# An attention block on eight cores: the last steps reordered (last exponential, stores, PSUM banks of the last pairs, last relus)

## The chip, the cores and the metric

The kernel runs on all 8 cores of one Trainium2 chip. Each core handles one eighth of the batch and no core talks to another. The metric is device time in microseconds of the slowest core. On each core TensorE (PE), VectorE (DVE), ScalarE (ACT), GpSimd (POOL) and SyncE (SP) work through their own instruction streams in program order; semaphores written by hand order them against each other.

## The reference

An attention block with a residual projection and a relu; 512 sequences of 64 tokens, width 128, 8 heads of 32, all in fp32.

```python
B, N, D = (512, 64, 128)
H, ATT = (8, 32)
SCALE = ATT ** (-0.5)
Q = jnp.einsum('bnd,hdk->bhnk', x, W_Q)
K = jnp.einsum('bnd,hdk->bhnk', x, W_K)
V = jnp.einsum('bnd,hdk->bhnk', x, W_V)
scores = jnp.einsum('bhnk,bhmk->bhnm', Q, K) * SCALE
attn = jax.nn.softmax(scores, axis=-1)
ctx = jnp.einsum('bhnm,bhmk->bhnk', attn, V)
ctx = ctx.transpose(0, 2, 1, 3).reshape(x.shape[0], x.shape[1], H * ATT)
res = x @ W_res
return jax.nn.relu(ctx + res)
```

## The kernel before

A core has 4096 tokens, cut into 32 tiles of 128 and 16 pairs of tiles (pairs 0 to 15; `LAST` is 15). fp32 operands are split into a rounded part (`x_hi`, `w_hi`) and a rest (`x_lo`, `w_lo`), and every projection is three matmuls (L304).

The work is a hand-made pipeline over steps s = 0 to 16; each engine has a `step(s)` of its own. For a pair q:

- PE projects keys and queries (two pairs at a time, into `kq_banks`); ACT copies them to SBUF.
- PE makes the scores (L360) in two halves, `first_scores` and `second_scores`, into `score_banks`.
- DVE takes the row maxima (`maxima`, L603), subtracts them (`shift`, L612 or L618) and, for pairs 0 to 13, turns 32 by 32 blocks (`turn_blocks`, L627). For these pairs ACT takes the exponential (`exp`, L524), and 16 DMAs for every two pairs move the blocks into place (`move_blocks`, L188): 8 issued by SP, 8 by POOL. Pairs 14 and 15 are turned by PE instead (`transpose`, L403), and ACT takes the exponential straight out of PSUM (`exp_turned_by_pe`, L530).
- PE projects values and residual together (`project_vr`) into `vr_banks`; pair 14 goes to `kq_banks`. ACT's `copy_vr` copies them out: four copies of values (L511) into a ring of 4 buffers `v_blocks`, one of the residual (L515). The copy of pair q waits until pair q - 4 has been attended, because it overwrites that pair's buffer, and until the residual of pair q - 5 has been added. At its end it raises `vr_copied`. The last pair's residual stays in PSUM.
- PE's `attend(q)` (L426) multiplies probabilities and values, five steps behind the scores; DVE divides by the sums (`context`: L632, L638), POOL adds the residual (`add_residual`, L269), ACT applies the relu (`finish`, L539), SP stores (L198). For the last pair DVE does all of this by itself, tile by tile (L646, L651, L661, L667).

There are four PSUM tensors of two banks each: `kq_banks`, `score_banks`, `vr_banks`, `ctx_banks`. Near the end they are used twice: `turn_psum` says where PE turns pairs 14 and 15, `ctx_of` where the sums of pairs 13 and 15 go. PE's order at the end is:

- step 14: attend 9, scores 14, project_vr 13, project_vr 14
- step 15: first scores of 15, attend 10, project_vr 15, attend 11, second scores of 15, transposes of 14
- step 16: attend 12, transposes of 15, attend 13, attend 14, attend 15

ACT's order is: step 14: copy_vr 12, exponential of 13, relu of 8; step 15: copy_vr 13, copy_vr 14, relu of 9, copy_vr 15, exponential of 14; then relu of 10, exponential of 15, relus of 11 to 14. These are program orders: an instruction that waits holds up everything behind it on its engine.

Of the kernel before, what the change touches and what calls it, by code (L numbers as in the profile page):

```python
# [7 lines left out]
def build_attention_program(nc: bass.Bass, x_t: bass.AP, w_t: bass.AP, out: bass.AP):  # L8
# [10 lines left out]
    ALU = mybir.AluOpType  # L19
# [32 lines left out]
    with ctx:  # L52
# [101 lines left out]

        def vr_psum(q):

            return (kq_banks if q == LAST - 1 else vr_banks)[:, :].rearrange("p (u n) -> p u n", u=2)

        def turn_psum(q):

            return {LAST - 1: kq_banks, LAST: score_banks}[q]

        def ctx_of(q):
            banks = {LAST - 2: kq_banks, LAST: score_banks}.get(q, ctx_banks)
            return banks[:, :].rearrange("p (u n) -> p u n", u=2)[:, :, 0:H * (ATT + 1)].rearrange(
                "p u (h e) -> p u h e", h=H)

# [24 lines left out]
        @block.sync  # L192
        def _(sp):
            def store(first, tiles, done, count):
                i, u = first // GT % O_RING, first % GT
                rows = out[first * TILE:(first + tiles) * TILE, :].rearrange("(t p) f -> p t f", p=TILE)
                sp.wait_ge(done, count)
                sp.dma_start(rows, out_sb[i][:, u:u + tiles, :]).then_inc(stored[i], 16)  # L198

            def step(s):  # L200
                if s % 2 == 0 and s - 1 in DMA_PAIRS:
                    sp.wait_ge(exped, s)
                    move_blocks(sp, (s - 1) // 2, SP_BLOCKS, moved)
                for q in CTX_PAIRS.get(s, []):
                    if q < LAST:
                        store(2 * q, 2, finished, q + 1)

            sp.dma_start(w_in[:, 0:F], w_t[:, 0:F]).then_inc(w_loaded[0], 16)
            sp.dma_start(w_in[:, F:2 * F], w_t[:, F:2 * F]).then_inc(w_loaded[1], 16)
            for i in range(1, len(X_LOADS)):  # L210
                a, b = X_LOADS[i]
                sp.dma_start(x_in[:, a:b], x_t[:, a:b]).then_inc(x_loaded[i], 16)
                if i == 2:
                    sp.dma_start(w_in[:, 2 * F:], w_t[:, 2 * F:]).then_inc(w_loaded[2], 16)
            for s in range(STEPS):
                step(s)
            store(TILES - 2, 1, last_finished, 1)

            groups = TILES // GT
            for i in range(O_RING):  # L220
                stores = 2 * len(range(i, groups, O_RING)) + (1 if (groups - 1) % O_RING == i else 0)
                sp.wait_ge(stored[i], 16 * stores)

        @block.gpsimd
        def _(pool):
# [44 lines left out]
                                        context_sb[q % C_RING][:, :, :], ALU.add).then_inc(added, 1)  # L270

            def step(s):
                for q in CTX_PAIRS.get(s, []):
                    if q < LAST:
                        add_residual(q)
                if s % 2 == 0 and s - 1 in DMA_PAIRS:
                    pool.wait_ge(exped, s)
                    move_blocks(pool, (s - 1) // 2, POOL_BLOCKS, pool_moved)
                if s == 0:
                    rest_x(4)  # L280
                if s + 5 < PAIRS:
                    rest_x(s + 5)
# [13 lines left out]
        def _(pe):  # L296
# [81 lines left out]
            def project_vr(q):  # L378
                if q == 0:

                    pe.wait_ge(vr_weights_split, 1)
                    pe.wait_ge(queries_copied, 2)
                elif q == LAST - 1:
                    pe.wait_ge(queries_copied, query_copies(LAST))
                elif q == LAST:
                    pe.wait_ge(vr_copied, q - 1)
                else:
                    pe.wait_ge(vr_copied, q)
# [47 lines left out]
            def step(s):  # L436
# [21 lines left out]
                    transpose(LAST - 1)  # L458
                else:
                    attend(LAST - 3)  # L460
                    transpose(LAST)
                    for q in (LAST - 2, LAST - 1, LAST):
                        attend(q)

            pe.wait_ge(zeros_set, 1)
            keep_busy(8)
# [8 lines left out]
        def _(act):  # L475
# [60 lines left out]
            def finish(q):  # L536
                o = out_sb[q // 2 % O_RING][:, q % 2 * 2:q % 2 * 2 + 2, :]
                act.wait_ge(added, q + 1)
                nc.scalar.activation(o, o, ACT.Relu).then_inc(finished, 1)  # L539

            def step(s):
                if s >= 2:
                    copy_vr(s - 2)
                if s == LAST:
                    copy_vr(LAST - 1)
                    for q in CTX_PAIRS[s - 1]:
                        finish(q)
                    copy_vr(LAST)
                if s - 1 in DMA_PAIRS:
                    exp(s - 1)  # L550
                elif s == LAST:
                    exp_turned_by_pe(s - 1)
# [8 lines left out]
            a, b = X_LOADS[0]  # L561
            act.dma_start(x_in[:, a:b], x_t[:, a:b]).then_inc(x_loaded[0], 16)
            round_x(0)
            copy_queries(0)
            round_x(1)
            round_x(2)
            round_x(3)
            copy_keys(1)
# [5 lines left out]
            exp_turned_by_pe(LAST)  # L574
            for q in (LAST - 4, LAST - 3, LAST - 2, LAST - 1):
                finish(q)
            act.wait_ge(last_finished, 2)
            act.dma_start(out[(TILES - 1) * TILE:, :],
                          out_sb[LAST // 2 % O_RING][:, GT - 1, :]).then_inc(stored[LAST // 2 % O_RING], 16)
# [2 lines left out]
        def _(dve):  # L582
# [78 lines left out]
                nc.vector.tensor_tensor(out_sb[g % O_RING][:, 2 + u, :], vr_psum(LAST)[:, u, F:2 * F],  # L661
                                        context_sb[LAST % C_RING][:, u, :], ALU.add).then_inc(last_added, 1)

            def finish_last(u):
                o = out_sb[LAST // 2 % O_RING][:, 2 + u, :]
                dve.wait_ge(last_added, u + 1)
                nc.vector.tensor_scalar(o, o, 0.0, None, ALU.max).then_inc(last_finished, 1)  # L667

            def round_x(q):
                dve.wait_ge(x_loaded[x_load_of(q)], 16)  # L670
                nc.vector.tensor_copy(x_hi[:, columns(q)], x_in[:, columns(q)]).then_inc(more_x_rounded, 1)  # L671
# [26 lines left out]
            for u in range(2):  # L698
                invert_last(u)
                scale_last(u)  # L700
                add_last(u)
                finish_last(u)


# [24 lines left out]
```

## Time and profile before

| | us |
|---|---|
| median of 2 runs | 107.88 (107.53 to 108.23) |
| profiled execution | 107.76 |
| its span on the slowest core (core 4) | 105.9 |
| spans of the 8 cores | 103.1 to 105.9 |
| PE busy on core 4 | 93.9 (89%) |
| DVE, ACT, POOL busy | 81.2, 75.5, 65.0 |

A span runs from the first to the last instruction of a core. The 107.76 is the whole execution, so 1.86 us lie around the span. Times in rows are microseconds from the span's start. In a timeline row stand: start, duration, engine, line, operation, what it writes and reads, the count of merged instructions, and in brackets the idle time of the engine before it and what ended that. SPq, ACTq and POOLq are the DMA issues of these engines. "issue" means that the profile shows nothing that the engine waited for.

### The profile page before, as it was taken

The page shows a single profiled execution, that of the slowest core. Times are in us where ns is not written, and L with a number is a line of the kernel's source. Part 1 is how long each engine was busy: PE and PEld are TensorE (multiplying, and loading weights), DVE is VectorE, ACT ScalarE, POOL GpSimd, SP SyncE. Part 2 cuts the span into 40 slices and gives each one's busy share as a digit, 9 for nine tenths or more (in the row PEclk, how much of TensorE's full clock was granted, in tenths as well). Part 3 has the DMA queues.
Part 4 walks back from the last instruction along what each step waited for, and adds up shares of the span by engine and source line. Part 5 has one row for each costly group of instructions (what it writes and reads, how often), then busy time and mean ns, then how long its engine had stood idle before and what let it go on. Part 6 is the DMA issues. An engine that isn't in the chain of part 4 may idle for free.

```text
span 105.9 us, 4995 instructions; the slowest of 8 cores (103.1 to 105.9 us)
## 1 busy us (share of the span) xinstructions
PE 93.9 (89%) x2219; PEld 73.0 (69%) x2219; DVE 81.2 (77%) x103; ACT 75.5 (71%) x134; POOL 65.0 (61%) x106
## 2 busy tenths in 40 slices
PE   5999699799999999999999999999999999987500
PEld 2367577677787878787878777777787877776500
DVE  1433999998989898989898989888889843681960
ACT  4121655979898688888888888888897986967220
POOL 7002797769249939972898189906970596524710
PEclk9999999999999999999999999999999999999997
DMA  1788410027306611845086318730775067433453
GB/s 43 220 222 262 190 59 0 6 55 233 115 0 171 202 36 22 276 142 166 12 250 202 103 55 244 229 125 9 224 224 153 6 193 228 125 98 123 145 183 114
DMA packets 10021, 14.48 MB, mean 137 GB/s; under 512 B 2192, under 2 KB 6800, under 8 KB 9872
## 3 DMA queue, kind: packets, MB, share of 16 engines
q1 hardware_dynamic: 7920, 10.23, 30.4%
q0 software_dynamic: 1792, 3.67, 12.7%
q8 instruction: 17, 0.28, 1.1%
q10 hardware_dynamic: 288, 0.26, 0.7%
q14 instruction: 4, 0.03, 0.1%
HBM read 2.62 MB, written 4.19 MB: 64 GB/s over the span
## 4 chain that ended last, share of the span: by engine, by line
PE 79%; DVE 15%; issue 2%; ACT 1%
PE kq_banks L304 21%; PE score_banks L360 19%; PE vr_banks L304 18%; PE ctx_banks L426 13%; PE ctx_banks L434 4%; DVE row_max L603 3%; DVE x_hi L671 3%; DVE shifted L612 2%; PE kq_banks L426 1%; DVE turned L627 1%; DVE shifted L618 1%; PE score_banks L403 1%; PE score_banks L426 1%; DVE out_sb L661 1%; DVE context_sb L651 1%
## 5 line engine op out<-in xcount | busy, mean ns | idle before, releaser
L188 POOL DMA_DIRECT2D probs_t<-probs x56 | 27.8, 503 | 2.4 <-ACT probs L524 2.4
L269 POOL TENSOR_TENSOR out_sb<-res_sb,context_sb 128x512 f32<-128x512 f32 x15 | 19.3, 1288 | 15.3 <-DVE context_sb L638 15.3
L511 ACT ACTIVATE v_blocks<-vr_banks 64x256 f32<-64x256 f32 x60 | 23.0, 384 | 5.2 <-PE vr_banks L304 4.7
L603 DVE TENSOR_REDUCE row_max<-score_banks 128x16 f32<-128x1024 f32 x16 | 19.6, 1223 | 7.9 <-PE score_banks L360 7.9
L360 PE MATMUL score_banks<-kT,qT 32*64 32x64 f32 x1024 | 22.3, 223 | 2.1 <-DVE shifted L612 0.5
L360 PEld LDWEIGHTS score_banks<-kT,qT 32*64 32x64 f32 x1024 | 17.9, 132 | 7.5 <-PE score_banks L360 3.4
L252 POOL TENSOR_TENSOR x_lo<-x_in,x_hi 128x256 fp32r<-128x256 f32 x15 | 10.9, 732 | 17.0 <-DVE x_hi L671 9.3
L627 DVE STREAM_TRANSPOSE turned<-shifted 128x1024 f32<-128x1024 f32 x14 | 17.4, 1245 | 0.5
L612 DVE TENSOR_TENSOR shifted<-score_banks,row_max 128x1024 f32<-128x1024 f32 x14 | 17.1, 1224 | 0.5
L426 PEld LDWEIGHTS ctx_banks<-v_blocks,probs_t 128*32 128x32 f32 (+1 forms) x864 | 13.7, 111 | 4.4 <-issue 3.9
L426 PE MATMUL ctx_banks<-v_blocks,probs_t 128*32 128x66 f32 (+1 forms) x864 | 15.9, 222 | 0.2 <-ACT v_blocks L511 0.2
L304 PE MATMUL kq_banks<-x_hi,w_lo 128*128 128x512 f32 (+1 forms) x32 | 14.1, 442 | 0.9 <-POOL x_lo L252 0.9
L524 ACT ACTIVATE probs<-turned 128x1024 f32<-128x1024 f32 x14 | 14.7, 1051 | 0.0
L304 PE MATMUL kq_banks<-x_lo,w_hi 128*128 128x512 f32 (+1 forms) x32 | 12.4, 388 | 0.0
L304 PE MATMUL kq_banks<-x_hi,w_hi 128*128 128x512 f32 (+1 forms) x32 | 12.2, 383 | 0.0
L304 PE MATMUL vr_banks<-w_lo,x_hi 128*128 128x512 f32 x30 | 11.9, 397 | 0.0
L304 PE MATMUL vr_banks<-w_hi,x_lo 128*128 128x512 f32 x30 | 11.7, 390 | 0.0
L539 ACT ACTIVATE out_sb<-out_sb 128x512 f32<-128x512 f32 x15 | 9.4, 625 | 3.2 <-POOL out_sb L269 3.2
L304 PE MATMUL vr_banks<-w_hi,x_hi 128*128 128x512 f32 x30 | 11.7, 389 | 0.0
L489 ACT ACTIVATE kT<-kq_banks 128x1024 f32<-128x1024 f32 x7 | 7.2, 1026 | 4.1 <-PE kq_banks L304 4.1
L638 DVE TENSOR_TENSOR context_sb<-ctx_banks,inv_sum 128x512 f32<-128x512 f32 x14 | 9.7, 692 | 0.5
L493 ACT ACTIVATE qT<-kq_banks 128x1024 f32<-128x1024 f32 x7 | 7.2, 1027 | 3.6 <-PE kq_banks L304 3.6
(62 smaller groups left out, 104.2 us busy)
## 6 DMA issues: line engine op xcount, KB each, us to landing
out<-out_sb SPq DMA_DIRECT2D x15, 256.0 KB, 2.4
probs_t<-probs SPq DMA_DIRECT2D x56, 64.0 KB
probs_t<-probs POOLq DMA_DIRECT2D x56, 64.0 KB
x_in<-x_t SPq DMA_DIRECT2D x1, 1024.0 KB, 12.0
x_in<-x_t SPq DMA_DIRECT2D x1, 512.0 KB, 9.3
w_in<-w_t SPq DMA_DIRECT2D x2, 128.0 KB, 3.1
x_in<-x_t SPq DMA_DIRECT2D x1, 256.0 KB, 8.4
w_in<-w_t SPq DMA_DIRECT2D x1, 256.0 KB, 8.6
```

The costliest lines, as they stand in the source:

```text
L188: eng.dma_start(probs_t[g % P_RING][to:to + BLOCK, n, :, :, :].rearrange("p u hp k -> p (u hp k)"), probs[g % 2][BLOCK * n:BLOCK * n + BLO ...
L252: nc.gpsimd.tensor_tensor(x_lo[:, c], x_in[:, c], x_hi[:, c].bitcast(fp32), ALU.subtract).then_inc(x_split, 1)
L269: nc.gpsimd.tensor_tensor(out_sb[i][:, u, :], res_sb[q % R_RING][:, :, :], context_sb[q % C_RING][:, :, :], ALU.add).then_inc(added, 1)
L304: last = nc.tensor.matmul(psum, stationary, moving, start=(n == 0), stop=(n == 2))
L360: last = nc.tensor.matmul(score[j][N * b:N * b + N, u, 2 * c + i, :], qT[q // 2 % 2][rows, c, tok], kT[q // 2 % 2][rows, c, tok], start=Tr ...
L426: last = nc.tensor.matmul(ctx_of(q)[to, u].rearrange("p (j hp) e -> p j hp e", j=2)[:, :, hp, :], stationary, v_blocks[q % V_RING][:, u, n ...
L511: last = nc.scalar.activation(v_blocks[q % V_RING][64 * j:64 * j + 64, :, b, :, j, 0:ATT], v[:, :, j, :, :], ACT.Copy)
L524: nc.scalar.activation(probs[q // 2 % 2][:, :, u, :].rearrange("p c u k -> p c (u k)"), turned[q % 2][:, :, :], ACT.Exp, scale=SCALE).then ...
L603: nc.vector.tensor_reduce(out=row_max[q % 2][:, :], in_=score_banks[:, :].rearrange("p (h k) -> p h k", k=N), axis=AX.X, op=ALU.max).then_ ...
L612: last = nc.vector.tensor_tensor(shifted[q % 2][:, :].rearrange("p (kh h k) -> p h kh k", kh=2, h=2 * H), score_banks[:, :].rearrange("p ( ...
L627: nc.vector.transpose(turned[q % 2][:, :, :].rearrange("p c q -> p (c q)"), shifted[q % 2][:, :]).then_inc(turns_made, 1)
L638: nc.vector.tensor_tensor(context_sb[q % C_RING][:, :, :].rearrange("p u (h k) -> p u h k", h=H), ctx_of(q)[:, :, :, 0:ATT], inv_sum[q % 2 ...
```

## The change

It touches the order of instructions and which PSUM banks the last pairs use; the arithmetic stays.

- ACT, step 14: the exponential of pair 13 stands ahead of `copy_vr(12)` instead of behind it.
- SP: a step's store stands one step later, so behind the block moves of an even step. POOL, step 14: the block moves stand ahead of `add_residual(9)`.
- Banks: `project_vr(13)` goes to `kq_banks`, `project_vr(14)` to `vr_banks`, `project_vr(15)` to `kq_banks`. Pair 14 is turned in `vr_banks`, and the sum of pair 13 goes to `vr_banks`. The waits follow: pair 13 waits for the last query copy, pair 14 for `vr_copied` of 13 (the copy of pair 12), pair 15 for `vr_copied` of 15 (the copy of pair 14; before it was 14, the copy of pair 13).
- PE, step 16: attend 12, attend 13, transposes of 15, attend 14, attend 15.
- ACT, step 15: `copy_vr(15)` stands ahead of the relu of pair 9.
- The relus of the last two tiles move from DVE (L667) to ACT, behind the relu of pair 14.
- ACT, start: `round_x(1)` stands ahead of `copy_queries(0)`.

```diff
--- before.py
+++ after.py
@@ -154,14 +154,14 @@
 
         def vr_psum(q):
 
-            return (kq_banks if q == LAST - 1 else vr_banks)[:, :].rearrange("p (u n) -> p u n", u=2)
+            return (kq_banks if q in (LAST - 2, LAST) else vr_banks)[:, :].rearrange("p (u n) -> p u n", u=2)
 
         def turn_psum(q):
 
-            return {LAST - 1: kq_banks, LAST: score_banks}[q]
+            return {LAST - 1: vr_banks, LAST: score_banks}[q]
 
         def ctx_of(q):
-            banks = {LAST - 2: kq_banks, LAST: score_banks}.get(q, ctx_banks)
+            banks = {LAST - 2: vr_banks, LAST: score_banks}.get(q, ctx_banks)
             return banks[:, :].rearrange("p (u n) -> p u n", u=2)[:, :, 0:H * (ATT + 1)].rearrange(
                 "p u (h e) -> p u h e", h=H)
 
@@ -201,9 +201,8 @@
                 if s % 2 == 0 and s - 1 in DMA_PAIRS:
                     sp.wait_ge(exped, s)
                     move_blocks(sp, (s - 1) // 2, SP_BLOCKS, moved)
-                for q in CTX_PAIRS.get(s, []):
-                    if q < LAST:
-                        store(2 * q, 2, finished, q + 1)
+                for q in CTX_PAIRS.get(s - 1, []):
+                    store(2 * q, 2, finished, q + 1)
 
             sp.dma_start(w_in[:, 0:F], w_t[:, 0:F]).then_inc(w_loaded[0], 16)
             sp.dma_start(w_in[:, F:2 * F], w_t[:, F:2 * F]).then_inc(w_loaded[1], 16)
@@ -214,6 +213,9 @@
                     sp.dma_start(w_in[:, 2 * F:], w_t[:, 2 * F:]).then_inc(w_loaded[2], 16)
             for s in range(STEPS):
                 step(s)
+            for q in CTX_PAIRS[LAST + 1]:
+                if q < LAST:
+                    store(2 * q, 2, finished, q + 1)
             store(TILES - 2, 1, last_finished, 1)
 
             groups = TILES // GT
@@ -270,10 +272,14 @@
                                         context_sb[q % C_RING][:, :, :], ALU.add).then_inc(added, 1)
 
             def step(s):
+                if s == LAST - 1:
+
+                    pool.wait_ge(exped, s)
+                    move_blocks(pool, (s - 1) // 2, POOL_BLOCKS, pool_moved)
                 for q in CTX_PAIRS.get(s, []):
                     if q < LAST:
                         add_residual(q)
-                if s % 2 == 0 and s - 1 in DMA_PAIRS:
+                if s % 2 == 0 and s - 1 in DMA_PAIRS and s < LAST - 1:
                     pool.wait_ge(exped, s)
                     move_blocks(pool, (s - 1) // 2, POOL_BLOCKS, pool_moved)
                 if s == 0:
@@ -380,9 +386,9 @@
 
                     pe.wait_ge(vr_weights_split, 1)
                     pe.wait_ge(queries_copied, 2)
+                elif q == LAST - 2:
+                    pe.wait_ge(queries_copied, query_copies(LAST))
                 elif q == LAST - 1:
-                    pe.wait_ge(queries_copied, query_copies(LAST))
-                elif q == LAST:
                     pe.wait_ge(vr_copied, q - 1)
                 else:
                     pe.wait_ge(vr_copied, q)
@@ -458,9 +464,10 @@
                     transpose(LAST - 1)
                 else:
                     attend(LAST - 3)
+                    attend(LAST - 2)
                     transpose(LAST)
-                    for q in (LAST - 2, LAST - 1, LAST):
-                        attend(q)
+                    attend(LAST - 1)
+                    attend(LAST)
 
             pe.wait_ge(zeros_set, 1)
             keep_busy(8)
@@ -538,15 +545,23 @@
                 act.wait_ge(added, q + 1)
                 nc.scalar.activation(o, o, ACT.Relu).then_inc(finished, 1)
 
+            def finish_last(u):
+                o = out_sb[LAST // 2 % O_RING][:, 2 + u, :]
+                act.wait_ge(last_added, u + 1)
+                nc.scalar.activation(o, o, ACT.Relu).then_inc(last_finished, 1)
+
             def step(s):
+                if s == LAST - 1:
+
+                    exp(s - 1)
                 if s >= 2:
                     copy_vr(s - 2)
                 if s == LAST:
                     copy_vr(LAST - 1)
+                    copy_vr(LAST)
                     for q in CTX_PAIRS[s - 1]:
                         finish(q)
-                    copy_vr(LAST)
-                if s - 1 in DMA_PAIRS:
+                if s - 1 in DMA_PAIRS and s < LAST - 1:
                     exp(s - 1)
                 elif s == LAST:
                     exp_turned_by_pe(s - 1)
@@ -561,8 +576,8 @@
             a, b = X_LOADS[0]
             act.dma_start(x_in[:, a:b], x_t[:, a:b]).then_inc(x_loaded[0], 16)
             round_x(0)
+            round_x(1)
             copy_queries(0)
-            round_x(1)
             round_x(2)
             round_x(3)
             copy_keys(1)
@@ -574,6 +589,8 @@
             exp_turned_by_pe(LAST)
             for q in (LAST - 4, LAST - 3, LAST - 2, LAST - 1):
                 finish(q)
+            for u in range(2):
+                finish_last(u)
             act.wait_ge(last_finished, 2)
             act.dma_start(out[(TILES - 1) * TILE:, :],
                           out_sb[LAST // 2 % O_RING][:, GT - 1, :]).then_inc(stored[LAST // 2 % O_RING], 16)
@@ -661,11 +678,6 @@
                 nc.vector.tensor_tensor(out_sb[g % O_RING][:, 2 + u, :], vr_psum(LAST)[:, u, F:2 * F],
                                         context_sb[LAST % C_RING][:, u, :], ALU.add).then_inc(last_added, 1)
 
-            def finish_last(u):
-                o = out_sb[LAST // 2 % O_RING][:, 2 + u, :]
-                dve.wait_ge(last_added, u + 1)
-                nc.vector.tensor_scalar(o, o, 0.0, None, ALU.max).then_inc(last_finished, 1)
-
             def round_x(q):
                 dve.wait_ge(x_loaded[x_load_of(q)], 16)
                 nc.vector.tensor_copy(x_hi[:, columns(q)], x_in[:, columns(q)]).then_inc(more_x_rounded, 1)
@@ -699,7 +711,6 @@
                 invert_last(u)
                 scale_last(u)
                 add_last(u)
-                finish_last(u)
 
 
 def kernel(r_x, L0_rec_W_Q, L0_rec_W_K, L0_rec_W_V, L0_rec_W_res):
```

## Rows read from the trace of the kernel before

**Rows 1.** The page's first line, and PE in the stretch of full steps (windows view).

```profile
span 105.9 us, 4995 instructions; the slowest of 8 cores (103.1 to 105.9 us)
...
core 4: us, PE busy (x) PEld busy (x) DVE busy (x) ACT busy (x) POOL busy (x), PEclk, DMA share, GB/s
40.00:82.00 42.00, 41.37 (x1068) 32.96 (x1059) 37.22 (x43) 35.69 (x62) 29.32 (x45) 1.00 0.51 154
```

**Rows 2.** Chain that ended last, its tail: start, duration, what, count of instructions.

```profile
88.15 1.58 PE vr_banks L304 x6
89.73 1.11 PE ctx_banks L426 x64
...
93.01 1.24 DVE shifted L618
...
94.30 1.09 PE score_banks L403 x8
...
95.97 0.69 issue
96.65 0.78 PE kq_banks L426 x38
...
102.27 0.29 DVE out_sb L667
```

**Rows 3.** Timeline of ACT, steps 14 to 16, core 4.

```profile
83.15 1.05 ACT L524 ACTIVATE probs<-turned 128x1024 f32<-128x1024 f32 x1
...
88.26 1.57 ACT L511 ACTIVATE v_blocks<-kq_banks 64x256 f32<-64x256 f32 x4 [0.94 <-issue]
89.85 0.60 ACT L515 ACTIVATE res_sb<-kq_banks 128x512 f32<-128x512 f32 x1
90.34 0.62 ACT L539 ACTIVATE out_sb<-out_sb 128x512 f32<-128x512 f32 x1
90.91 1.57 ACT L511 ACTIVATE v_blocks<-vr_banks 64x256 f32<-64x256 f32 x4
92.50 1.09 ACT L530 ACTIVATE probs_t<-kq_banks 128x512 f32<-128x512 f32 x2
```

**Rows 4.** Timeline of PE: first projection of pair 14; attend 12, core 4.

```profile
84.94 0.39 PE L304 MATMUL kq_banks<-w_lo,x_hi 128*128 128x512 f32 x1
...
92.72 1.14 PE L426 MATMUL ctx_banks<-v_blocks,probs_t 128*32 128x66 f32 x64 [0.18 <-ACT v_blocks L511]
```

**Rows 5.** Timeline of DVE: turning pair 13; the last four steps, core 4.

```profile
80.68 1.25 DVE L627 STREAM_TRANSPOSE turned<-shifted 128x1024 f32<-128x1024 f32 x1
...
98.57 0.26 DVE L632 RECIPROCAL inv_sum<-ctx_banks 128x16 f32<-128x16 f32 x1
98.87 0.69 DVE L638 TENSOR_TENSOR context_sb<-ctx_banks,inv_sum 128x512 f32<-128x512 f32 x1
...
100.62 0.58 DVE L667 TENSOR_SCALAR out_sb<-out_sb 128x256 f32<-128x256 f32 x1
101.12 0.20 DVE L646 RECIPROCAL inv_sum<-score_banks 128x8 f32<-128x8 f32 x1
```

**Rows 6.** Timelines of POOL (two rows) and SP (one), core 4.

```profile
84.49 3.93 POOL L188 DMA_DIRECT2D probs_t<-probs  x8
...
98.55 2.50 POOL L269 TENSOR_TENSOR out_sb<-res_sb,context_sb 128x512 f32<-128x512 f32 x2 [2.00 <-DVE context_sb L638]
...
85.17 6.01 SPq L188 DMA_DIRECT2D probs_t<-probs  x8
```

**Rows 7.** The same stall inside attend 13 on core 2; the queue of instruction fetches.

```profile
95.79 0.78 PE L426 MATMUL kq_banks<-v_blocks,probs_t 128*32 128x66 f32 x38 [1.50 <-issue]
...
q8 instruction: 17, 0.28, 1.1%
```

**Rows 8.** Timelines of the start: ACT and DVE of core 4, then DVE of core 1.

```profile
7.90 0.41 ACT L497 ACTIVATE x_hi<-x_in 128x256 fp32r<-128x256 f32 x1
10.67 0.73 ACT L497 ACTIVATE x_hi<-x_in 128x256 fp32r<-128x256 f32 x2 [2.36 <-DMA x_in<-x_t]
...
13.29 3.34 DVE L671 CAST x_hi<-x_in 128x256 fp32r<-128x256 f32 x2
...
12.84 1.33 DVE L671 CAST x_hi<-x_in 128x256 fp32r<-128x256 f32 x2
```

## The prediction

> **What bounds the kernel now.** I read first the stretch of full steps, then the chain of waits from its end backwards, then one engine after the other in the timeline of the end.
>
> In the full steps PE is busy 41.37 of 42.00 us at the full granted clock, 2.4 GHz [rows 1]. PE sets the pace there, and nothing that is merely sooner or later on SP, POOL or ACT can gain in that stretch as long as no new wait reaches PE. So the start and the end decide.
>
> In the end the chain runs over PE's projection of pair 15 (88.15), attend 11 (89.73), the second scores of 15, the row maxima and the shift of pair 15 on DVE (ended 94.25), the transposes of 15 (94.30), attend 13 with a gap of 0.69 in it that the profile calls issue, attends 14 and 15, and DVE's work on the last pair up to 102.56 [rows 2]. The reader should see that PE's projection of pair 15 stands on this chain: what is late there makes the score maxima of the last pair late, and everything behind them.
>
> Two gaps are not what they are named. ACT's idle 0.94 ahead of copy_vr(14) has no releaser [rows 3]; by the code the copy waits until pair 10 is attended, and attend 10 ends at 88.15 where the chain's projection starts [rows 2], 0.11 before ACT does. And PE's 0.18 ahead of attend 12 is put down to a value copy of a later pair [rows 4]; by the code it waits for the block moves of pairs 12 and 13, whose last DMA SP had issued at 91.18 [rows 6].
>
> **The change, part by part.**
>
> Exponential of 13 first. DVE has turned pair 13 at 81.93 [rows 5], so the exponential runs about 81.95 to 83.00 instead of 83.15 to 84.20, and copy_vr(12) behind it. A value and residual copy takes 90.45 - 88.26 = 2.19 [rows 3], so it ends at about 85.14. The projection of pair 14 now writes to vr_banks and has to wait for that: 85.16 instead of 84.94 [rows 4], **+0.2** on PE. The value copy of 12 and behind it the relu of 8 wait for the exponential; nobody else needs them. On SP the 8 moves start at the exponential's end, with no store ahead of them, so some 2.1 us sooner than 85.17 and they end at about 89.1 instead of 91.18; POOL's 8 start 1.45 sooner, at 83.04 instead of 84.49, and hold add 9 back until 83.04 + 3.93 = 87.0, so it ends at 88.3 (1.25 each) [rows 6]. That is just level with attend 10's end (88.35 now), which copy_vr(14) needs anyway; 0.1 later would be 0.1 more. The earlier landing takes away the 0.18 ahead of attend 12 [rows 4], but behind attend 12 (92.72 + 1.14 = 93.86) PE waited another 0.44 for the shift that ended at 94.25 [rows 2], so it gains nothing.
>
> Stores behind moves. In the full steps the moves start sooner by about a store's issue and a relu, and the stores a step later. The attends use the blocks five steps on, and a buffer of out_sb is refilled three groups later: nothing, either way, since PE has no wait there [rows 1].
>
> The banks of pairs 13 to 15. Here the change adds a wait. The projection of pair 15 now waits until copy_vr(14) is done, not copy_vr(13). copy_vr(14) cannot start before attend 10 has ended, and attend 10 stands right ahead of the projection on PE. So PE stands still for the whole copy: attend 10 ends at 88.15 + 0.2 = 88.35, the copy runs from 88.46 to 90.65, the projection starts at 90.67 instead of 88.15: **+2.5**. Behind it on PE are queued attend 11, the second scores of 15 and the transposes of 14; DVE waits for the scores, ACT for attend 11. The shift of 15 ends at 94.25 + 2.5 = 96.75, attend 11 at 93.35.
>
> The order at the end. attend 13 now comes ahead of the transposes of 15. Its sum goes to vr_banks, where pair 14 was turned, so it waits for the exponential of 14. On ACT: copy_vr(15) from 90.91 + 2.5 = 93.41 to 95.00 (before: 90.91 to 92.50), then the relu of 9, now behind it, a slot of 0.57 (90.34 to 90.91), then the exponential, 1.09, to 96.66 [rows 3]. attend 13 runs from 96.70 to 97.77 (64 matmuls as attend 12, about 1.07), and the transposes start at 97.77 instead of 94.30: +3.47. For that, attend 13 and its gap no longer stand behind them: before, 95.39 to 97.43 [rows 2], **-2.04**. The sums on DVE that began at 98.57 [rows 5] begin at 100.00: +1.43.
>
> The last relus. DVE's first relu held the next tile from 100.62 to 101.12 [rows 5], 0.50, and the second stood at the very end, 0.29 to 102.56 [rows 2]. Without them DVE's last add, which ended when the last relu began at 102.27, ends at 102.27 + 1.43 - 0.50 = 103.20. On ACT the relus stand behind the relu of 14: that waits for POOL's add, which now starts with the scaled sums of 14 (before, 98.87 + 0.69 = 99.56 [rows 5]; now 100.99) and takes 1.25 [rows 6], so 102.25, plus 0.62 gives 102.9, then the first half relu. The trace has no relu of 128x256 on ACT; two copies of that shape took 0.73 [rows 8], and the 128x512 relu took 0.62 [rows 3]. I take 0.4, between 0.37 and 0.62, for the last one: 103.2 + 0.4 = 103.6 against 102.56, **+1.05** in all so far. The Trainium skill, "ScalarE: Activation LUTs", Rules for kernel authors, has relu on VectorE and not on ScalarE. By that the move costs: left on DVE, the relus would take 0.50 and 0.29 as before and end at 103.20 + 0.50 + 0.29 = 103.99, so the rows say that here, with POOL's add beside it, ACT is sooner by about 0.4.
>
> The gap in attend 13. PE stops after the 26th of 64 matmuls on core 4 (0.69) and on core 2 at the same matmul (1.50) [rows 2, 7], with nothing that released it; instructions reach PE by a queue of their own, 17 packets of together 0.28 MB [rows 7]. I read it as instructions arriving late. As many PE instructions as before stand ahead of it, so the spot now falls some 35 matmuls into attend 13, about 97.3. If instructions then come as late after PE as before, **+0.69** is back on the path, because the transposes of 15 now stand behind attend 13. Bounds: nothing, if PE's wait of 2.3 us lets the fetch catch up; 1.9, if it is delivered as long after the second scores of 15 as before (90.84 to 96.65, 5.8 us [rows 2]; now from 93.35, so 99.2 against 97.3). I take 0.69, the row's own. The Trainium skill, "Runtime: NRT & Kernel Launch", Instruction fetch mechanics, has the sequencer fetch 16 KiB blocks over its own queue, at a cost that is mostly hidden. The rows agree with the queue (0.28 MB in 17 packets), but not with hidden; by the rule the time would be 0.69 less, 108.8.
>
> The start. round_x(1) ahead of copy_queries(0): pair 1's x was there when ACT came to it at 7.90, with no wait [rows 8]. PE takes up pair 1 only after the scores of pair 0, and POOL's next rests wait for the x of pairs 2 and 3 (ACT waited 2.36 for that load). Nothing; if x comes later than the queries, up to 0.5 of delay, hidden by DVE's casts of 3.34 behind it.
>
> The sum: 1.05 + 0.69 = 1.74 on the profiled execution's 107.76 gives **109.5**. That execution lies 0.1 under the median of 107.88, less than the two runs differ (107.53 to 108.23), so I don't correct for it.
>
> **Rivals.**
>
> A longer stop for instructions. It decides from about 1.2 us on. For it: core 2 stopped 1.50 in the same place; the code after the new wait runs as fast as before, so the fetch gets no more time than before. Against: the moves are off the DMA queues by then. With 1.5 to 1.9 the time is 110.3 to 110.7, slower by over 2%.
>
> copy_vr(14) is not held by attend 10. The profile names no releaser for its 0.94 [rows 3]. Were it something that the change takes away, it would run 0.8 sooner, and the time would be 108.7. Against: the code's wait and the 0.11 between the two.
>
> Not slower: the start gains. Core 4's two casts of pairs 4 and 5 took 3.34, core 1's 1.33 [rows 8], while POOL was working beside them. If the sooner rest of pair 1 let POOL be done before the casts, up to 2.0 would come back: 107.5. It decides only above 1.74. Against: POOL's queue waits there for a load that the change leaves where it was.
>
> That the end is bound by the landing of the moves, so that the sooner exponential shows, is a fourth: attend 12's 0.18 speaks for it, the 0.44 that PE then waited for the shift against it. It would gain no more than 0.18 of the sum, 109.3, inside the forecast.
>
> **How the numbers follow.** The forecast, 108.8 to 110.0 (the stop between 0 and 1.2), has 0.60; the longer stop 0.22; the copy that starts sooner 0.10; the gain at the start 0.05; 0.03 is left for what I don't see, to either side. The range 108.2 to 110.7 holds the first two and about half of the third. About 2% is what a measurement of this kernel can tell from no change: 105.7 to 110.0. Slower by over 2% are the longer stop and the forecast's upper edge, 0.27; faster by over 2% is left 0.02; within 2% the rest, 0.71.
>
> **What would show it.** PE idle for about 2.3 us between attend 10 and the projection of pair 15, released by ACT's residual copy of pair 14; the shift of pair 15 ended 2.5 later; attend 13 ahead of the transposes of 15, started by ACT's exponential; a gap without a releaser inside it; no L667 row, and two 128x256 relus as ACT's last. The prediction is wrong if PE does not stand still ahead of pair 15's projection, or if the gap is far from 0.69.

## The result: slower, and the profile after

| | before | after |
|---|---|---|
| median, same chip, us | 107.96 (10 runs, 107.35 to 108.69) | 111.17 (13 runs, 109.70 to 112.02) |
| ratio after / before | | 1.026, 95% interval 1.021 to 1.032 |
| profiled execution, us | 107.76 | 111.62 |
| spans of the 8 cores, us | 103.1 to 105.9 | 105.8 to 109.9 |

The ratio leaves out runs in which one die was disturbed more than the other; as the kernel itself lowers the granted clock of some of its cores in nearly every run, in those kept too (the lowest core of each has 0.953 to 0.975), part of what is left out may be its own doing. The forecast of 109.5 (108.2 to 110.7) was too low.

Four cores of the changed kernel: span and mean granted clock. Cores 0, 1, 2 and 6, not shown, stand at 0.979 to 0.992.

```profile
core 3: 107.5 us, clock 0.992
core 4: 109.5 us, clock 0.953
core 5: 109.9 us, clock 0.966
...
core 7: 109.4 us, clock 0.969
```

Timeline of PE on core 5, the slowest, from attend 10 on.

```profile
87.64 1.14 PE L432 MATMUL ctx_banks<-v_blocks,probs_t 128*32 128x66 f32 x64
91.18 0.50 PE L310 MATMUL kq_banks<-w_lo,x_hi 128*128 128x512 f32 x1 [2.40 <-ACT res_sb L522]
...
92.65 0.63 PE L310 MATMUL kq_banks<-w_hi,x_hi 128*128 128x512 f32 x1
93.20 1.99 PE L432 MATMUL ctx_banks<-v_blocks,probs_t 128*32 128x66 f32 x64
...
98.79 1.13 PE L432 MATMUL vr_banks<-v_blocks,probs_t 128*32 128x66 f32 x64 [0.68 <-ACT probs_t L537]
99.86 1.09 PE L409 MATMUL score_banks<-identity,shifted 128*128 128x128 f32 x8
```

The same on core 3.

```profile
87.03 1.14 PE L432 MATMUL ctx_banks<-v_blocks,probs_t 128*32 128x66 f32 x64
90.58 0.50 PE L310 MATMUL kq_banks<-w_lo,x_hi 128*128 128x512 f32 x1 [2.41 <-ACT res_sb L522]
...
91.85 0.39 PE L310 MATMUL kq_banks<-w_hi,x_hi 128*128 128x512 f32 x1
92.17 1.14 PE L432 MATMUL ctx_banks<-v_blocks,probs_t 128*32 128x66 f32 x64
...
96.90 1.14 PE L432 MATMUL vr_banks<-v_blocks,probs_t 128*32 128x66 f32 x64 [0.89 <-ACT probs_t L537]
97.97 1.09 PE L409 MATMUL score_banks<-identity,shifted 128*128 128x128 f32 x8
```

Both show the stop ahead of pair 15's projection, 2.40 and 2.41, released by ACT's residual copy: the new wait. All eight cores have it (2.40 to 2.43). Behind it the two part. On core 3 attend 11 takes 1.14, on core 5 it takes 1.99, and the last projection matmul 0.63 instead of 0.39. Attend 13 runs in one piece of 64 on both: the gap of before [rows 2, 7] is gone. On core 4 the first matmul behind the stop is slow already:

```profile
89.81 0.80 PE L310 MATMUL kq_banks<-w_lo,x_hi 128*128 128x512 f32 x1 [2.40 <-ACT res_sb L522]
```

Windows of core 5 and of core 3: length, busy time by engine, granted clock, DMA share, GB/s.

```profile
core 5: us, PE busy (x) PEld busy (x) DVE busy (x) ACT busy (x) POOL busy (x), PEclk, DMA share, GB/s
90.00:92.00 2.00, 0.82 (x4) 0.68 (x5) 0.00 (x0) 1.10 (x3) 1.23 (x1) 1.00 0.13 39
92.00:94.00 2.00, 2.00 (x36) 1.30 (x38) 0.00 (x0) 0.00 (x0) 0.00 (x0) 0.55 0.00 0
94.00:96.00 2.00, 2.00 (x77) 1.76 (x69) 0.70 (x2) 0.68 (x2) 0.00 (x0) 0.59 0.04 8
96.00:98.00 2.00, 2.00 (x76) 1.78 (x72) 1.97 (x3) 1.93 (x5) 1.28 (x1) 1.00 0.00 0
```

```profile
88.00:90.00 2.00, 0.17 (x12) 0.00 (x1) 0.95 (x2) 1.60 (x5) 0.87 (x2) 1.00 0.57 189
90.00:92.00 2.00, 1.42 (x6) 1.05 (x6) 0.00 (x0) 0.53 (x1) 0.63 (x1) 1.00 0.02 7
92.00:94.00 2.00, 2.00 (x99) 1.67 (x98) 0.60 (x2) 0.57 (x2) 0.00 (x0) 1.00 0.03 8
```

This is what the prediction did not have. After the stop the clock of core 5 falls from 2.4 to 1.2 GHz (means of 0.55 and 0.59 in two stretches), while PE is busy all the time, and comes back before 96. Core 7 does the same; on core 4 it falls while PE still stands (0.76 from 88 to 90, then 0.50). The other five keep the full clock in this stretch. The Trainium skill, "TensorE: Matmul & The Clock Gate", HAM oscillation — how this bites in real kernels, describes this chain: a wait leaves PE idle, the clock drops, and the work behind the wait starts at half rate. The rows agree on core 4; on cores 5 and 7 the fall comes some matmuls later, and the five others show that the same stop does not always do it.

What each core lost, from the end of attend 10 (88.15 before [rows 2]) to the end of the span: before 105.9 - 88.15 = 17.75; core 3 107.5 - 88.17 = 19.33, so +1.6; core 5 109.9 - 88.78 = 21.12, so +3.4. Of the 1.8 between these two, the transposes of 15 account for 1.3 (11.08 against 9.80 behind attend 10); the rest lies behind pair 14's relu.

The end of ACT's timeline, core 5 after, and then core 4 of the kernel before.

```profile
101.52 1.67 ACT L546 ACTIVATE out_sb<-out_sb 128x512 f32<-128x512 f32 x3
104.52 0.63 ACT L546 ACTIVATE out_sb<-out_sb 128x512 f32<-128x512 f32 x1 [1.32 <-POOL out_sb L271]
105.05 0.70 ACT L551 ACTIVATE out_sb<-out_sb 128x256 f32<-128x256 f32 x2
```

```profile
101.08 0.63 ACT L539 ACTIVATE out_sb<-out_sb 128x512 f32<-128x512 f32 x1 [0.59 <-POOL out_sb L269]
```

Take the relu of pair 14, whose store of 256 KB follows at once. Before, it ends at 101.71, 4.2 ahead of the span's end. After, it ends at 105.15, 4.75 ahead of it. Ahead of it, with 1.32 of idle time between, stand three relus in a row (pairs 11, 12 and 13), 1.67 together, each with its store behind it. Both facts return below.

### The profile page after: what moved, and what is told of

The parts are those of the page before. It is cut to its first block, busy times and chain, and to the rows that moved or that the text cites. A ratio compares the mean times of both kernels' runs of the same rounds, so it can differ in the third digit from the quotient of the medians.

```text
span 109.9 us, 4995 instructions; the slowest of 8 cores (105.8 to 109.9 us)
## 1 busy us (share of the span) xinstructions
PE 96.8 (88%) x2219; PEld 74.8 (68%) x2219; DVE 78.1 (71%) x101; ACT 76.2 (69%) x136; POOL 65.1 (59%) x106
## 4 chain that ended last, share of the span: by engine, by line
PE 73%; ACT 7%; POOL 5%; DVE 4%; DMA 4%; issue 2%; POOLq 1%; ACTq 0%
PE kq_banks L310 23%; PE score_banks L366 17%; PE vr_banks L310 16%; PE ctx_banks L432 12%; POOL probs_t L188 4%; DMA x_in<-x_t 4%; ACT v_blocks L518 3%; PE ctx_banks L440 2%; POOL out_sb L271 1%; POOLq L52 1%; ACT out_sb L546 1%; DVE turned L644 1%; DVE row_max L620 1%; DVE shifted L629 1%; PE vr_banks L432 1%
## 5 line engine op out<-in xcount | busy, mean ns | idle before, releaser
L271 POOL TENSOR_TENSOR out_sb<-res_sb,context_sb 128x512 f32<-128x512 f32 x15 | 19.3, 1287 | 14.2 <-DVE context_sb L655 14.1
L518 ACT ACTIVATE v_blocks<-vr_banks 64x256 f32<-64x256 f32 x56 | 21.5, 383 | 5.4 <-PE vr_banks L310 3.9
L432 PEld LDWEIGHTS ctx_banks<-v_blocks,probs_t 128*32 128x32 f32 (+1 forms) x864 | 14.4, 115 | 4.6 <-issue 4.3
L432 PE MATMUL ctx_banks<-v_blocks,probs_t 128*32 128x66 f32 (+1 forms) x864 | 16.8, 229 | 0.0
L310 PE MATMUL kq_banks<-x_hi,w_lo 128*128 128x512 f32 (+1 forms) x32 | 14.6, 455 | 0.5 <-ACT x_hi L504 0.5
L310 PE MATMUL kq_banks<-x_lo,w_hi 128*128 128x512 f32 (+1 forms) x32 | 12.9, 403 | 0.0
L310 PE MATMUL vr_banks<-w_lo,x_hi 128*128 128x512 f32 x28 | 11.0, 393 | 0.0
L310 PE MATMUL vr_banks<-w_hi,x_lo 128*128 128x512 f32 x28 | 10.9, 389 | 0.0
L310 PE MATMUL vr_banks<-w_hi,x_hi 128*128 128x512 f32 x28 | 10.9, 389 | 0.0
L649 DVE RECIPROCAL inv_sum<-ctx_banks 128x16 f32<-128x16 f32 x14 | 3.6, 257 | 10.1 <-PE ctx_banks L432 9.8
```

What stands on the lines that cost most here:

```text
L271: nc.gpsimd.tensor_tensor(out_sb[i][:, u, :], res_sb[q % R_RING][:, :, :], context_sb[q % C_RING][:, :, :], ALU.add).then_inc(added, 1)
L310: last = nc.tensor.matmul(psum, stationary, moving, start=(n == 0), stop=(n == 2))
L432: last = nc.tensor.matmul(ctx_of(q)[to, u].rearrange("p (j hp) e -> p j hp e", j=2)[:, :, hp, :], stationary, v_blocks[q % V_RING][:, u, n ...
L518: last = nc.scalar.activation(v_blocks[q % V_RING][64 * j:64 * j + 64, :, b, :, j, 0:ATT], v[:, :, j, :, :], ACT.Copy)
```

## Experiments

### The wait without the stop, and the stop without the idle time

`e1_wait_13` lets pair 15's projection wait for the copy of pair 13, as before; the rest of the change stays.

```diff
-                elif q == LAST - 1:
+                elif q >= LAST - 1:
                     pe.wait_ge(vr_copied, q - 1)
```

> The changed kernel with one number back: the projection of pair 15 waits for the copy of pair 13 (which frees its banks), not of pair 14. Theory (the stop of 2.4 us ahead of pair 15's projection costs twice: it delays the last pair by 2.5 us, and on some cores the granted clock then falls to 1.2 GHz): no stop, no core below full clock before the last matmul, PE's transposes of 15 about 1.2 later than in the kernel before but without attend 13 behind them, 106.5 us, or 107.2 if the gap of 0.69 in attend 13 comes back. Rival (the fall of the clock comes with the new order of the end or with the chip, not with the stop): some core's clock falls again, 108 to 109 us.

107.07, ratio 1.001 (0.999 to 1.003): no stop, no fall of the clock. PE on core 7:

```profile
93.47 0.74 PE L432 MATMUL vr_banks<-v_blocks,probs_t 128*32 128x66 f32 x34 [0.89 <-ACT probs_t L537]
94.87 0.66 PE L432 MATMUL vr_banks<-v_blocks,probs_t 128*32 128x66 f32 x30 [0.66 <-issue]
```

The gap in attend 13 is back, at the 35th matmul, where the prediction had put it; three of eight cores have it (0.61 to 0.66), and on a fourth attend 13 takes 1.51 instead of 1.14. So without the later wait there is no loss, and the rest of the change together brings nothing.

`e2_busy` keeps the wait, but PE runs matmuls of zeros into the free banks while it waits; the values computed stay.

```diff
+                elif q == LAST:
+                    pe.wait_ge(vr_copied, q - 1)
+                    for _ in range(10):
+                        nc.tensor.matmul(kq_banks[:, 0:512], zeros[:, 0:128], zeros[:, :], start=True, stop=True)
+                    pe.wait_ge(vr_copied, q)
```

> The changed kernel with its wait, but PE multiplies zeros (10 matmuls of 512 columns, about 2.2 us, into the banks that pair 15's projection will overwrite) while it waits. Theory (the stop costs once as a delay and once by the clock): the delay stays, the projection still starts at the end of the copy of pair 14, but no core's clock falls: 108.8 us, 109.5 with the gap in attend 13. Rival (the clock falls for another reason): 110.6 to 111.2 us as the changed kernel.

`e8_half_busy` is the same with 5 of them.

> The changed kernel with 5 instead of 10 matmuls of zeros of 512 columns in PE's stop, so that PE stands still for about 1.2 of the 2.4 us and starts attend 11 no sooner and no later than in the changed kernel. Theory A (what drops the clock is that PE stands still for the whole 2.4 us; half of it isn't enough): no core's granted clock falls below full level after the stop, time as e2, ratio 1.020 to 1.025. Theory B (any stop of a us or more with attend 11's light load behind it is enough): the clock falls to half on some cores, as in the changed kernel, ratio 1.026 to 1.035, with transposes of 15 a us or two later on those cores.

109.48, ratio 1.022 (1.019 to 1.025), and 109.07, ratio 1.019 (1.014 to 1.025). The stop of e2 and of e8 on core 3:

```profile
86.67 2.33 PE L396 MATMUL kq_banks<-zeros 128*128 128x512 bf16 x10
89.15 0.50 PE L310 MATMUL kq_banks<-w_lo,x_hi 128*128 128x512 f32 x1
```

```profile
86.41 1.25 PE L396 MATMUL kq_banks<-zeros 128*128 128x512 bf16 x5
88.89 0.50 PE L310 MATMUL kq_banks<-w_lo,x_hi 128*128 128x512 f32 x1 [1.23 <-ACT res_sb L527]
```

The projection starts no sooner than in the changed kernel (2.4 behind attend 10), yet in the profiles of both no core's clock falls there, in e8 with some 1.2 of idle time left neither. Theory A of e8 holds. The 109.48 of e2 is the figure expected with the gap in attend 13, but no core has the gap: the time goes elsewhere (below). The fall goes with PE's idle time, not with the lateness of what follows.

### The wait alone

`e3_before_wait` is the kernel before with that one wait; `e11_before_busy` adds the matmuls of zeros to it.

```diff
                 elif q == LAST:
-                    pe.wait_ge(vr_copied, q - 1)
+                    pe.wait_ge(vr_copied, q)
```

> The kernel before with nothing but the later wait: the projection of pair 15 waits for the copy of pair 14. Theory (the stop is the cause of both costs): PE stops for 2.3 us, the shift of pair 15 ends 2.3 later, so 110.2 us where the clock stays, and 111.5 to 112 on cores where it falls to 1.2 GHz, which some cores do in each run. Rival (the fall comes with the new order): 110.2 us, no core's clock falls before the last matmul.

> The kernel before with only the later wait of pair 15's projection (e3), and 10 matmuls of zeros in the stop, as in e2. Theory (in e3 the stop costs 2.3 to 2.5 and the lower clock behind it the rest): no core's granted clock falls below full level before the end, time 2.2 to 2.5 above before, ratio 1.020 to 1.024 (e3: 1.029), so that the lower clock is worth 0.5 to 0.9% and the rest of the change, e2 against this kernel, nothing. Rival (e3's 3.1 us are the stop and what it delays behind it, the clock costs nothing because PE waits for others there): ratio 1.027 to 1.032 as e3.

e3: 110.19, ratio 1.029 (1.026 to 1.033), and in its profile seven of eight cores lose clock. The fall is as the theory has it, the time is that of the rival, because the stop alone costs less than its length (e11). Its cores 0 and 1, and the windows of core 1:

```profile
core 0: 104.9 us, clock 0.994
core 1: 108.6 us, clock 0.956
```

```profile
88.00:90.00 2.00, 0.59 (x2) 0.50 (x2) 0.11 (x1) 1.85 (x4) 1.26 (x1) 0.70 0.47 145
90.00:92.00 2.00, 2.00 (x6) 1.32 (x4) 0.00 (x0) 0.00 (x0) 0.00 (x0) 0.50 0.52 170
92.00:94.00 2.00, 2.00 (x65) 1.74 (x64) 0.00 (x0) 0.00 (x0) 0.00 (x0) 0.50 0.00 0
94.00:96.00 2.00, 2.00 (x49) 1.71 (x39) 1.56 (x3) 1.53 (x4) 0.62 (x1) 0.59 0.03 8
```

e11: 109.07, ratio 1.013 (1.008 to 1.019), all cores at full clock in that stretch. Both expectations of e11 missed: it is cheaper than the stop's length. PE of its core 4:

```profile
95.81 1.09 PE L406 MATMUL score_banks<-identity,shifted 128*128 128x128 f32 x8 [0.79 <-DVE shifted L621]
96.83 1.14 PE L429 MATMUL kq_banks<-v_blocks,probs_t 128*32 128x66 f32 x64
```

Attend 13 is in one piece, on all eight cores, where before five of eight stood still in it for 0.24 to 1.50 and on the other three it took 1.29 to 1.57 instead of 1.14. The stop costs some 2.4 and pays back the gap: the instructions that came late are now there in time (see the gap in attend 13). That leaves three prices, as differences of ratios: the stop less the gap 1.3%, the lower clock 2.9 - 1.3 = 1.6%, and the rest of the change behind the stop, e2 against e11, 2.2 - 1.3 = 0.9%, a loss. The cores of e3 show the second as well: from the end of attend 10 to the end of the span it is 19.3 on core 0, whose clock stays, as in e11 (19.3 to 19.5), and 20.6 to 21.5 on the seven others. The intervals make the second 1.0 to 2.2% and the third 0.2 to 1.5%, and with e8 in place of e2 the third is 0.6%, no longer clear of noise. They do not add up to the changed kernel's 2.6% either: there, against e2, the lower clock is worth 0.4% with intervals that overlap, although on cores 4, 5 and 7 the transposes of 15 come 2.1, 1.3 and 1.2 us later than on core 3. e11 ran in another series than e2 and e3; each ratio is against the runs of before in its own series.

### Where the rest of the change loses what it gains

The store of pair 14 goes out when its relu ends. From there to the end of the span, median of the eight cores, it is 4.3 in the kernel before, 4.4 in e11, 4.9 in e1, 5.0 in e2. That is the loss of e2 against e11: the relu of 14 ends 15.1 behind attend 10 in e2 and 15.0 in e11. Windows of core 7 of e1, whose relu of 14 ends at 100.74, 4.66 ahead of its end:

```profile
100.00:101.00 1.00, 0.00 (x0) 0.00 (x0) 0.70 (x2) 0.89 (x3) 0.07 (x1) 1.00 1.11 211
101.00:102.00 1.00, 0.00 (x0) 0.00 (x0) 0.00 (x0) 0.35 (x2) 0.00 (x0) 0.74 1.09 214
102.00:103.00 1.00, 0.00 (x0) 0.00 (x0) 0.00 (x0) 0.00 (x0) 0.00 (x0) 0.50 1.08 207
103.00:104.00 1.00, 0.00 (x0) 0.00 (x0) 0.00 (x0) 0.00 (x0) 0.00 (x0) 0.50 0.99 217
```

The DMA engines are full up to 104, 1.4 ahead of the span's end: the last stores queue up. `e5_relu_11` lets the relu of pair 11, and with it its store, go ahead of the exponential of 15, where ACT stands idle.

```diff
             finish(LAST - 5)
+            finish(LAST - 4)
             exp_turned_by_pe(LAST)
-            for q in (LAST - 4, LAST - 3, LAST - 2, LAST - 1):
+            for q in (LAST - 3, LAST - 2, LAST - 1):
```

> The kernel of e1 (no stop of PE) with the relu of pair 11 ahead of the exponential of pair 15 on ACT, where ACT stood idle for 1.4 to 2.3 us; its store of 256 KB can then be issued near 94.5 instead of 97.8 us. Theory (what the change gains on PE and DVE is given back because three stores are issued within 1 us and the DMA engines are the bound of the last 4 us, share 0.99 to 1.11 from 99 to 104): the bytes left for the end fall by 256 KB, at 211 to 321 GB/s 0.8 to 1.2 us; the time from ACT's last issue to the end of the span falls from 4.2 towards the 3.35 of the kernel before, and the ratio to before from 1.001 to 0.992 to 0.996 (about 106.2 to 106.6). Rival (the longer time after the last issue is one store's own way, not the bytes queued ahead): nothing changes, ratio 1.000 to 1.002. Neither moves the last issue itself.

106.82, ratio 0.998 (0.995 to 1.001). Its core 1 (span 103.9): relu of 14, and DMA in the end.

```profile
99.07 0.63 ACT L546 ACTIVATE out_sb<-out_sb 128x512 f32<-128x512 f32 x1 [1.50 <-POOL out_sb L271]
```

```profile
100.00:101.00 1.00, 0.00 (x0) 0.00 (x0) 0.00 (x0) 0.32 (x2) 0.00 (x0) 1.00 0.40 133
101.00:102.00 1.00, 0.00 (x0) 0.00 (x0) 0.00 (x0) 0.00 (x0) 0.00 (x0) 0.99 1.04 343
```

The queue is gone, and from the end of the relu of 14 (99.70) to the end of the span it is 4.2 again; the median is 4.3, as before the change. The gain of 0.3% over e1 is in the direction of the theory and smaller than its 0.5 to 0.9%; the interval of each alone still holds 1.

The last relus were tried on DVE twice: `e4_relu_dve` on e1, `e12_relu_11_dve` on e5, both by taking `finish_last` from ACT back to DVE as before.

> As the run with the wait for pair 13, and the relus of the last two tiles back on DVE. Prediction's step (ACT ends 0.4 sooner than DVE would): 0.4 us slower than with the relus on ACT, about 106.9 us. Rival (the page's rule, relu belongs on VectorE): 0.2 us or more faster, since the last relu on ACT stands behind the relu of pair 14.

> The kernel of e5 (no stop of PE, relu of pair 11 ahead of the exponential of 15) with the last two relus back on DVE. In e4 against e1 this made no difference, but there the queue of stores set the end. Theory (the prediction's step on the last relus was right in sign and was only covered by that queue): ACT's last issue comes some 0.3 to 0.4 later than in e5 and nothing swallows it, ratio to before 1.000 to 1.003 against 0.998 for e5. Rival (it is worth nothing: ACT's two relus at the end take as long as DVE's, because they run behind the relu of 14): ratio 0.997 to 0.999.

e4: 107.29, ratio 1.002 (0.999 to 1.004). e12: 106.63, ratio 0.997 (0.994 to 1.000). With and without the queue, the engine of the last relus makes no difference to the time, and the prediction's 0.4 in ACT's favour is not there. The last relu itself does end sooner on ACT, on core 0 0.61 behind the relu of 14 in e1 and 0.84 in e4, but the end does not follow it. `e9_half_first` moves the first half's relu and store ahead of those of pair 14 (SP's part of the edit is left out here):

```diff
-            for q in (LAST - 3, LAST - 2, LAST - 1):
-                finish(q)
-            for u in range(2):
-                finish_last(u)
+            for q in (LAST - 3, LAST - 2):
+                finish(q)
+            finish_last(0)
+            finish(LAST - 1)
+            finish_last(1)
```

> The kernel of e5 with the relu of the first half of pair 15 ahead of the relu of pair 14 on ACT, and its store ahead of that of pair 14 on SP. In e5 ACT waits some 1.3 us for POOL's add of 14 while the first half's sum is there 0.4 sooner; one relu of 0.35 moves out of the end of ACT's chain. Theory (with the queue of stores shortened, the last issues set the end, some 3.6 to 3.8 us after them): ACT's last issue comes 0.3 sooner and the time falls by 0.2 to 0.3, ratio to before 0.994 to 0.997 (e5: 0.998). Rival (the landing of the 256 KB of pair 14, issued no sooner than in e5, sets the end): no change against e5, ratio 0.997 to 0.999.

107.42, ratio 0.998 (0.995 to 1.001), as e5: the rival. Core 4, span 104.8:

```profile
99.55 0.42 ACT L552 ACTIVATE out_sb<-out_sb 128x256 f32<-128x256 f32 x1 [1.13 <-DVE out_sb L681]
99.92 0.63 ACT L547 ACTIVATE out_sb<-out_sb 128x512 f32<-128x512 f32 x1
```

Relu of 14 ends at 100.55, and the span 4.25 later, though the first half's store went ahead of pair 14's. The kernel ends 4.2 behind pair 14's relu, as it did before the change, whatever the order of the half tiles.

### The gap in attend 13

`e6_relu_9` puts the relu of pair 9 behind the exponential of 14 (in step 15, behind `exp_turned_by_pe(s - 1)`), so that attend 13 can start sooner; `e7_both` has this and e5's edit, `e10_half_first_relu_9` this and e9's.

> The kernel of e1 with the relu of pair 9 behind the exponential of pair 14 on ACT instead of ahead of it. The exponential starts 0.63 sooner, and attend 13, which waits 0.89 for it, could begin some 0.6 sooner, transposes of 15 and everything behind them too. Theory: on the cores where the instructions of attend 13 are there the whole end moves forward by 0.5 to 0.6, and where attend 13 stands still at its 35th matmul (three of eight cores of e1) the stop grows by as much as attend 13 starts sooner, because the instructions arrive when they arrive: there nothing is gained. The kernel's time is that of the slowest core, so the ratio falls to 0.996 to 1.000 (from 1.001). Rival (the stop is of fixed length, from the matmul that meets it): all cores gain 0.6, ratio 0.995 or less, with the stop still at 0.6 to 0.7.

107.06, ratio 1.002 (0.998 to 1.005). PE of its core 4:

```profile
91.83 0.74 PE L432 MATMUL vr_banks<-v_blocks,probs_t 128*32 128x66 f32 x34
93.74 0.66 PE L432 MATMUL vr_banks<-v_blocks,probs_t 128*32 128x66 f32 x30 [1.17 <-issue]
```

Attend 13 starts sooner, and stands still at the same matmul for up to 1.17, on six cores of eight instead of three. The ratio lies above both expectations, but the stop has no length of its own: it ends when the instructions arrive. The trace holds the arrival. PE's instructions come in blocks of 16 KB over queue q8. The one block on core 4 of the kernel before, in the DMA view from 93.70 to 95.10 (packets, MB, share of 16 engines):

```profile
q8 instruction: 1, 0.02, 6.0%
```

It lands at 95.08, and PE goes on at 96.65, 1.57 later. In all 33 such stops of attend 13, of 0.22 to 1.50, in nine kernels, PE goes on 1.28 to 1.72 behind the landing of a block; on the cores without any stop the block landed 1.4 or more ahead of that matmul.

> Both edits of e5 and e6 on the kernel of e1. If the two gains lie one behind the other on the path (chain to the last issue, then the queue of stores), they add: ratio 0.986 to 0.993, about 105.6 to 106.3. If the bytes of the stores alone set the end, it is no better than e5.

106.77, ratio 0.999 (0.996 to 1.002), no better than e5. The two gains do not add.

> The same edit on the kernel of e7. Cores whose attend 13 does not stand still begin the transposes of 15 some 0.5 sooner than in e9, the others no sooner. Theory: ratio 0.992 to 0.997; since the slowest core sets the time and in e7 two to three of eight stood still, no better than e9 by more than 0.2%.

107.59, ratio 0.999 (0.996 to 1.003), no better than e9; the hoped-for 0.992 to 0.997 is missed. No version here is measurably faster than the kernel before; e12 comes closest.

## Why the prediction was wrong, point by point

**The stop.** As predicted in place and releaser, 2.40 for 2.3. What it sets off was missed, the clock. The prediction read the full granted clock in the full steps [rows 1] and took it along to the end, through a stop that it had put there itself; neither the sum nor a rival had a fall in it. It is worth 1.6% in e3 against e11; in the changed kernel, core 5 against core 3, 1.3 us. One of its rivals even leaned on code behind the wait that runs as fast as before. The 0.1 in length is mostly POOL's add of 9, which on core 3 ends at 88.23, 0.06 behind attend 10, and releases the copy; the prediction had named that edge.

**The gap.** +0.69 was put back on the path; its lower bound, nothing, was the case. Counted from the end of attend 10, the block of instructions lands about when it did (6.3 to 7.8 before; 6.7 to 7.4 on the five cores at full clock after), while the spot in attend 13 has moved to 9.3 on core 3: too late to meet a gap. The mechanism, instructions that arrive late, was right, as the landings, e1 and e6 show; the predicted +0.69 did appear where the stop was taken away.

**The order at the end.** 2.5 of the stop was to shrink to +1.43 at the sums, 1.07 won back. Of that, 0.69 was the gap of before going off the path; it went, but the stop alone takes it away as well (e11). The other 0.38 was lost again: counted from the end of attend 10, attend 13 was to begin 96.70 - 88.35 = 8.35 later, and on core 3 it is 96.90 - 88.17 = 8.73, made up of some 0.1 each in the stop, ahead of `copy_vr(15)`, in the relu of 9, and between the exponential and attend 13.

**The last relus.** The prediction followed DVE to its last relu and counted ACT's as 0.4 sooner. The end hung on another chain: POOL's add of 14, the relu of 14, its store, 4.2. The Trainium skill, "ScalarE: Activation LUTs", Rules for kernel authors, has relu on VectorE; e4 and e12 show no price for either engine here.

**Stores.** Their order was priced at nothing. With the relus of 11, 12 and 13 in one go behind the exponential of 15, the stores fill the DMA engines: 0.5 on core 5 (4.75 against 4.2), nothing to 0.9 on the others (4.25 to 5.07). Sending the one of pair 11 ahead takes the queue away (e5).

**The sum.** Counted from the end of attend 10, which leaves the +0.2 ahead of it out, the prediction had 1.74 - 0.2 = 1.5; core 5 shows 3.4. Core 3, at full clock, shows 1.6, which looks right but is luck: the 0.69 that did not come covers the 0.4 of the order and the 0.4 of the relus. On core 5 the difference of 1.9 is: the clock 1.3, the 0.4 of the order and the 0.4 of the relus that were not won, the queue 0.5, less the 0.69 that did not come. The failing step is the price of the wait: it was put at its own length, with the full clock behind it, where the clock fell to half on three cores. With the stop filled, the kernel stands at 1.019 to 1.022 (e8, e2), 110.1 to 110.4 us by the 107.96 of before: inside the range, though above 109.5 by the relus and the stores. The rival of a longer stop for instructions (110.3 to 110.7) came nearest to the time, by a mechanism that did not occur.

**The start.** Priced at nothing. It was not tried alone; within e1 the whole rest comes out at 1.001.

Open: why the same stop drops the clock on some cores and not on others, and not in every run on the same ones (core 0 of e3, five cores of the changed kernel); and why the block of instructions lands up to 1.6 us sooner or later on cores that run the same program.

## What to carry to other kernels

A wait that stops PE costs its own length, less what was late behind it anyway, and can cost the clock of what follows, so a forecast of a new stop needs a case at half clock; work of no use in the stop keeps the clock, but the cure is not to wait for a copy that itself waits for the matmuls just ahead (e1). Trace the end back from the last byte: here a store of a full pair, not the last instruction, and what is bunched ahead of it on the queues. A gap that the profile calls issue can be instructions that land late: it stays at the same instruction and fills whatever time is won ahead of it, so look up the landing on the instruction queue.

## What the runs showed of the hardware

- 2.4 us without a matmul brought PE to 1.2 GHz on three of eight cores (seven of eight in e3); 1.23 us after 1.25 us of zeros did not, on any core of e8's profile. It fell in the stop or, on cores 5 and 7 of the changed kernel, about a microsecond behind it.
- Instructions for PE arrive at a pace of their own, and PE went on 1.28 to 1.72 behind the landing of their block: a stop of up to 0.66 in e1 became up to 1.17 when PE came to it sooner (e6), and none when PE had waited 2.4 ahead of it.
- At a share of about 1 the DMA engines moved 207 to 217 GB/s in the last stores of e1 (core 7, 100 to 104) and 321 in the microsecond ahead of these; in e5, with the queue gone, a stretch at 1.04 showed 343. What makes the difference is not shown.
